# Loading a fused recurrent and attention kernel's parameters as two arrays, with a wait for each weight

## What was changed

The ten small parameter columns arrive as one array `params` of 17 columns and attention's four weights as one array `qkvo`, both issued by ScalarE; GpSimd issues no load here. `mean_w` is written by VectorE instead of loaded. The single count `loaded` becomes `params_loaded` (also counts `w_in`), `w_loaded[0]` (`w_hh`), `w_loaded[1]` (`w_ih`, `w_out`) and `late_loaded` (the group matrix and `bs`). The order of the maxima is `w_hh`, `w_ih`, `w_out` instead of `w_hh`, `w_out`, `w_ih`.

```diff
             def _(sp):
-                for dst, name in ((w_in[:], "L0_conv_w_in"), (w_hh, "L0_conv_w_hh"), (w_ih, "L0_conv_w_ih"),
-                                  (w_out, "L0_conv_w_out")):
-                    sp.dma_start(dst, d[name]).then_inc(loaded, 16)
+                for sem, dst, name in ((params_loaded, w_in[:], "L0_conv_w_in"), (w_loaded[0], w_hh, "L0_conv_w_hh"),
+                                       (w_loaded[1], w_ih, "L0_conv_w_ih"), (w_loaded[1], w_out, "L0_conv_w_out")):
+                    sp.dma_start(dst, d[name]).then_inc(sem, 16)
...
             def _(pe):
-                pe.wait_ge(qkv_loaded, 16 * 7)
-                pe.wait_ge(centred, 3)
-                pe.wait_ge(cols_ready, 2)
+                pe.wait_ge(qkv_loaded, 16)
+                pe.wait_ge(centred, 5)
+                pe.wait_ge(params_loaded, 32)
...
-                pe.wait_ge(loaded, 16 * NLOADS)
-
+                pe.wait_ge(params_loaded, 32)
+                pe.wait_ge(bound_step, 2)
                 nc.tensor.matmul(ps_y[:, 0:1], mean_w[:], ws[:]).then_inc(mean_ready, 1)
...
                 for n, (b0, b1) in enumerate(((0, EARLY), (EARLY, B))):
+                    pe.wait_ge(late_loaded, 32)
                     pe.wait_ge(moments_ready, n + 1)
...
             def _(act):
-                for dst, name in ((gb[:, 0:1], "L0_conv_gamma"), (gb[:, 1:2], "L0_conv_beta"), (b_in[:], "L0_conv_b_in"),
-                                  (b_ih[:], "L0_conv_b_ih"), (b_hh[:], "L0_conv_b_hh"), (ws[:], "L1_attn_Ws"),
-                                  (mean_w[:], "c_mean"), (b_out[:], "L0_conv_b_out"), (group_mean, "c_group_mean")):
-                    act.dma_start(dst, d[name]).then_inc(loaded, 16)
-                act.dma_start(bs[:], d["L1_attn_bs"].partition_broadcast(B)).then_inc(loaded, 16)
-                act.wait_ge(qkv_loaded, 16 * 7)
+                act.dma_start(params[:], d["params"]).then_inc(params_loaded, 16)
+                act.dma_start(spare[:, 0:4 * C], d["qkvo"]).then_inc(qkv_loaded, 16)
+                act.dma_start(group_mean, d["c_group_mean"]).then_inc(late_loaded, 16)
+                act.dma_start(bs[:], d["L1_attn_bs"].partition_broadcast(B)).then_inc(late_loaded, 16)
+                act.wait_ge(qkv_loaded, 16)
...
-                act.wait_ge(loaded, 16 * NLOADS)
+                act.wait_ge(params_loaded, 32)
                 act.wait_ge(scales_ready, 1)
...
             def _(dve):
-                dve.wait_ge(loaded, 16 * NLOADS)
+                v.memset(mean_w[:], 1.0 / C)
+                dve.wait_ge(params_loaded, 32)
...
-                for i, w in enumerate((w_hh, w_out, w_ih)):
+                for n, i, w in ((0, 0, w_hh), (1, 2, w_ih), (1, 1, w_out)):
+                    dve.wait_ge(w_loaded[n], 16 * (n + 1))
                     v.tensor_reduce(w_abs[:, 0, i:i + 1], w.rearrange("p k m -> p (k m)"), AX_X, ALU.max,
                                     apply_absolute_value=True)
...
             def _(pool):
-                for dst, name in ((w_t[:, 0, :], "L1_attn_Wq"), (w_t[:, 1, :], "L1_attn_Wk"), (w_t[:, 2, :], "L1_attn_Wv"),
-                                  (wo, "L1_attn_Wo"), (bq, "L1_attn_bq"), (bk, "L1_attn_bk"), (bv, "L1_attn_bv")):
-                    pool.dma_start(dst, d[name]).then_inc(qkv_loaded, 16)
                 nc.gpsimd.memset(halves, -0.5).then_inc(halves_ready, 1)
-                pool.wait_ge(qkv_loaded, 16 * 7)
-                nc.gpsimd.tensor_copy(bv_cols, bv.to_broadcast([C, C])).then_inc(cols_ready, 1)
-                nc.gpsimd.tensor_copy(bq_cols, bq.to_broadcast([C, C])).then_inc(cols_ready, 1)
+                pool.wait_ge(params_loaded, 32)
+                nc.gpsimd.tensor_copy(bv_cols, bv.to_broadcast([C, C])).then_inc(centred, 1)
+                nc.gpsimd.tensor_copy(bq_cols, bq.to_broadcast([C, C])).then_inc(centred, 1)
```

More of the change, by code:

```diff
@@ L97, in rnn_layer @@
         w_in = st.sb("w_in", [C, RIN])
+        params = st.sb("params", [128, 17])
+        gb, b_in, b_ih, b_hh = (params[:, i:j] for i, j in ((0, 2), (2, 4), (4, 8), (8, 12)))
+        ws, b_out, bq, bk, bv = (params[:, i:i + 1] for i in range(12, 17))
         i_hi = st.sb("i_hi", [128, KI, RH], F16)
@@ L101, in rnn_layer @@
         w_hh = w_stage[:]
-        b_in = st.sb("b_in", [128, KI])
-        b_ih = st.sb("b_ih", [128, KH])
-        b_hh = st.sb("b_hh", [128, KH])
         b_g = st.sb("b_g", [128, KH])
         stat_w = st.sb("stat_w", [C, 2, 32])
-        ws = st.sb("ws", [C, 1])
         bs = st.sb("bs", [B, 1])
@@ L129, in rnn_layer @@
         none = st.sb("none", [128, 2])
-        b_out = st.sb("b_out", [C, 1])
         gb_s = st.sb("gb_s", [C, 2])
         zeros = st.sb("zeros", [128, 512], F16)
-        gb = st.sb("gb", [C, 2])
         gb_abs = st.sb("gb_abs", [C, 2])
@@ L160, in rnn_layer @@
         wo, bv_cols, bq_cols = (spare[:, i * C:(i + 1) * C] for i in (3, 4, 5))
-        bq, bk, bv = (spare[:, i:i + 1] for i in range(6 * C, 6 * C + 3))
         w_mean = spare[:, 6 * C + 4:6 * C + 7]
@@ L185, in rnn_layer @@
         ps_w = [ps_h[0][i][:].rearrange("q g m t b -> q (g m t b)") for i in range(2)]
-        loaded = st.sem("rnn_loaded")
+        w_loaded = [st.sem(f"weights_loaded{i}") for i in range(2)]
+        params_loaded = st.sem("params_loaded")
+        late_loaded = st.sem("late_loaded")
         qkv_loaded = st.sem("qkv_loaded")
@@ L190, in rnn_layer @@
         centred = st.sem("qkv_centred")
-        cols_ready = st.sem("bias_columns_ready")
         products = st.sem("products_done")
@@ L205, in rnn_layer @@
         aggr_done = st.sem("aggr_done")
-        norm_step = st.sem("norm_step")
         moments_ready = st.sem("moments_ready")
@@ L247, in rnn_layer @@
         mem_ready = st.sem("mem_ready")
-        NLOADS = 14
         CONSTS = 6
@@ L716, in _ @@
                 v.tensor_tensor(s_in[:], s_all[:], w_scale[:, 1, 3:4], ALU.mult).then_inc(scales_ready, 1)
-                nch = Chain(dve, norm_step)
+                nch = Chain(dve, w_step, ch.n)
                 def aggregate(i):
@@ L833, in _ @@
                 nc.gpsimd.tensor_tensor(bn[:, 3:4], bn[:, 2:3], halves[:, 0:1], ALU.pow).then_inc(rstd_ready, 1)
+                pool.wait_ge(late_loaded, 32)
                 pool.wait_ge(consts_ready, CONSTS)
@@ L1755 @@
         "x": f["x"].reshape(B, C, L),
-        "L0_conv_gamma": f["L0_conv_gamma"][:, None],
-        "L0_conv_beta": f["L0_conv_beta"][:, None],
+        "params": np.concatenate([f["L0_conv_gamma"][:, None], f["L0_conv_beta"][:, None], f["L0_conv_b_in"].reshape(KI, 128).T,
+                                  f["L0_conv_b_ih"].reshape(KH, 128).T, f["L0_conv_b_hh"].reshape(KH, 128).T,
+                                  f["L1_attn_Ws"].reshape(C, 1)] + [f[k].reshape(C, 1) for k in (
+                                      "L0_conv_b_out", "L1_attn_bq", "L1_attn_bk", "L1_attn_bv")], 1),
+        "qkvo": np.concatenate([f["L1_attn_Wq"].T, f["L1_attn_Wk"].T, f["L1_attn_Wv"].T, f["L1_attn_Wo"]], 1),
         "L0_conv_w_in": f["L0_conv_w_in"].T,
-        "L0_conv_b_in": f["L0_conv_b_in"].reshape(KI, 128).T,
         "L0_conv_w_ih": rows(f["L0_conv_w_ih"].T, KI),
-        "L0_conv_b_ih": f["L0_conv_b_ih"].reshape(KH, 128).T,
         "L0_conv_w_hh": rows(f["L0_conv_w_hh"].T, KH),
-        "L0_conv_b_hh": f["L0_conv_b_hh"].reshape(KH, 128).T,
         "L0_conv_w_out": rows(f["L0_conv_w_out"].T, KH),
-        "L0_conv_b_out": f["L0_conv_b_out"][:, None],
-        "L1_attn_Ws": f["L1_attn_Ws"],
         "L1_attn_bs": f["L1_attn_bs"],
-        "L1_attn_Wq": f["L1_attn_Wq"].T,
-        "L1_attn_Wk": f["L1_attn_Wk"].T,
-        "L1_attn_Wv": f["L1_attn_Wv"].T,
-        "L1_attn_Wo": f["L1_attn_Wo"],
-        "L1_attn_bq": f["L1_attn_bq"][:, None],
-        "L1_attn_bk": f["L1_attn_bk"][:, None],
-        "L1_attn_bv": f["L1_attn_bv"][:, None],
         "L1_attn_bo": f["L1_attn_bo"][:, None],
```

## The program it belongs to

```python
def _L0_conv_ref(x, gamma, beta, w_in, b_in, w_ih, b_ih, w_hh, b_hh, w_out, b_out):
    xn = (x - mean) * jax.lax.rsqrt(var + BN_EPS)          # over batch and pixels
    xn = xn * gamma[None, :, None, None] + beta[None, :, None, None]
    seq = jnp.transpose(xn, (0, 2, 3, 1)).reshape(B, H * W, C)
    inp = tanhshrink(jnp.einsum('blc,ic->bli', seq, w_in) + b_in)
    xgate = jnp.einsum('bli,hi->blh', inp, w_ih) + b_ih + b_hh
    def step(h, xg):
        h_new = jnp.tanh(xg + h @ w_hh.T)                  # 1024 steps, one after another
        return (h_new, h_new)
    ...
    return jnp.einsum('blh,oh->blo', outputs, w_out) + b_out

x = x + _L0_conv_ref(_gn(x), ...)        # _gn: group norm, 32 groups
t = _to_tokens(x)
t = t + _L1_attn_ref(_ln_t(t), Wq, bq, Wk, bk, Wv, bv, Wo, bo, Ws, bs)   # spike-gated sparse attention
t = t + _L1_ffn_ref(_ln_t(t), ...)       # routed experts
```

## Where the time went without the edit

| What | Value |
|---|---|
| Time, median of 3 runs | 2966.62 us (2961.81 to 2968.17) |
| The profiled execution's own time | 2955.57 us |
| Its span in the trace | 2953.6 us |
| TensorE busy, over the span | 2752.6 us (93%) |
| VectorE busy | 1758.3 us (60%) |
| `bn_stats` over `x` (L748), first to last instruction | 28.14 to 71.42 us |
| First normalised tokens on GpSimd (L532) start | 79.05 us |
| The two products L592 and L595 on TensorE | 19.88 to 21.61 us |
| First issue of a chunk of `x` by SyncE (L267) | 2.60 us |

### One profiled run, no edit

The page is one execution under the profiler, slowest core; times in us unless marked ns, Lnnn a source line. Parts: engine busy times, 40 slices in busy tenths (PEclk is TensorE's granted clock), DMA queues, the critical chain, the costliest instruction groups (busy, mean ns, idle before and its releaser), DMA issues. The chain is left out here.

```text
span 2953.6 us, 152487 instructions
## 1 busy us (share of the span) xinstructions
PE 2752.6 (93%) x64289; PEld 2501.9 (85%) x64289; DVE 1758.3 (60%) x9990; ACT 2032.7 (69%) x6705; POOL 803.9 (27%) x1371
## 2 busy tenths in 40 slices
PE   1899999999999999999999999997999999898675
PEld 0799999999999999999999999995888888788332
DVE  7455555555555555555555555557777778788015
ACT  5677777777777777777777777774877888454000
POOL 3222222222222222222222222222221121232241
PEclk9999999999999999999999999998999999999677
DMA  7000000000000000000000000001100110111687
GB/s 273 4 5 5 5 5 5 5 5 5 5 5 5 5 5 5 5 5 5 5 5 4 5 5 5 5 5 47 37 30 37 37 37 16 43 40 51 226 267 307
DMA packets 63693, 115.84 MB, mean 39 GB/s; under 512 B 24768, under 2 KB 29696, under 8 KB 62880
## 3 DMA queue, kind: packets, MB, share of 16 engines
q1 hardware_dynamic: 52864, 90.18, 8.8%
q0 software_dynamic: 6624, 9.71, 0.9%
q10 hardware_dynamic: 3520, 6.20, 0.6%
HBM read 79.31 MB, written 25.30 MB: 35 GB/s over the span
## 5 line engine op out<-in xcount | busy, mean ns | idle before, releaser
L507 DVE CUSTOM_DVE_ANT_1 h_parts<-ps_ta,h_parts 128x64 f16<-128x64 f32 x1024 | 230.1, 225 | 658.7 <-ACT ps_ta L427 657.2
L425 ACT ACTIVATE h_parts<-ps_ha,z_undo 128x64 f16<-128x64 f32 x1024 | 318.5, 311 | 318.0 <-PE ps_ha L347 281.3
L347 PE MATMUL ps_ha<-h_parts,w_hi 128*128 128x32 f16 x8192 | 519.7, 177 | 0.2
L347 PE MATMUL ps_ha<-h_parts,w_lo 128*128 128x32 f16 x8192 | 514.9, 176 | 0.0
L347 PE MATMUL ps_hb<-h_parts,w_lo 128*128 128x32 f16 x8192 | 514.8, 176 | 0.0
L347 PE MATMUL ps_hb<-h_parts,w_hi 128*128 128x32 f16 x8192 | 514.6, 176 | 0.0
L347 PEld LDWEIGHTS ps_ha<-h_parts,w_hi 128*128 128x128 f16 x8192 | 395.2, 96 | 62.7 <-issue 52.3
L347 PE MATMUL ps_ha<-h_parts,w_hi_s 128*128 128x32 f16 x8192 | 368.3, 176 | 0.0
L347 PE MATMUL ps_hb<-h_parts,w_hi_s 128*128 128x32 f16 x8192 | 359.7, 176 | 0.0
L347 PEld LDWEIGHTS ps_hb<-h_parts,w_hi 128*128 128x128 f16 x8192 | 350.0, 96 | 0.0
L347 PEld LDWEIGHTS ps_ha<-h_parts,w_lo 128*128 128x128 f16 x8192 | 350.0, 96 | 0.0
(11 more groups left out here) (285 smaller groups left out, 7898.4 us busy)
## 6 DMA issues: line engine op xcount, KB each, us to landing
w<-in_w SPq DMA_DIRECT2D x32, 1024.0 KB, 8.2
r_b<-s_ln SPq DMA_DIRECT2D x32, 512.0 KB, 3.6
out_y<-x_sb SPq DMA_DIRECT2D x32, 512.0 KB, 14.5
x_sb<-in_x SPq DMA_DIRECT2D x7, 2048.0 KB, 23.6
s_wn<-wn POOLq DMA_DIRECT2D x16, 512.0 KB, 3.0
sm<-rows SPq DMA_DIRECT2D x384, 1.0 KB, 2.1
wn_c<-s_wn ACTq DMA_DIRECT2D x11, 512.0 KB, 8.9
wn_c<-s_wn SPq DMA_DIRECT2D x5, 512.0 KB, 8.4
```

Of the source, the lines that this page charges most:

```text
L347: ins = nc.tensor.matmul(ps_h[half][i][:, p, m % 2, s // 2, :], w[:, k, m * 128:(m + 1) * 128], hx[q][:, k, r, :], start=False, stop=last, ...
L425: nc.scalar.activation(h_hi[p][:, 2 * half:2 * half + 2, s, :], z, ACT.Tanh, scale=z_undo[:, 0:1]).then_inc(hi_ready[half], 1)
L507: nc.vector.tensor_tensor_reduce(h_lo[p][:, 2 * half:2 * half + 2, s, :], h[half][:], h_hi[p][:, 2 * half:2 * half + 2, s, :], H_SCALE, -3 ...
```

## Timing with the edit

New time over old: 0.9961, so close to no change.

| | Before | After |
|---|---|---|
| Median | 2961.23 us (15 runs, 2951.69 to 2970.30) | 2948.18 us (15 runs, 2943.65 to 2955.51) |
| Ratio, 95% interval | | 0.9961 (0.9948 to 0.9973) |
| Profiled execution: its own time, its span | 2955.57, 2953.6 us | 2954.35, 2952.5 us |
| First `bn_stats` | 28.14 us | 16.93 us |
| First matmul of the recurrence on `w_hi` | 92.2 us | 80.7 us |

The change is faster by 0.39%, which is 11.5 us of 2961, with an interval of 8.0 to 15.4 us. The medians differ by 13.1 us. The two profiled spans differ by only 1.1 us: the profiled execution of before lies 5.7 us under the median of its kernel's fifteen runs, that of after 6.2 us above.

The account below looks back on a forecast made before the run. VectorE was taken to bound the prologue, waiting for ScalarE's last small load. Moving bn_stats from 28.1 to 19 us gains 9 us: 2966.6 - 9 = 2957.6 us, predicted as 2957.5 us, range 2951 to 2964 us.

Parts of the forecast that it names:

- What bounds the prologue: Prologue: VectorE idles 18.59 us until ScalarE's last small load lands; starting bn_stats earlier than 28.14 us shortens the kernel equally.
- three chains: Prologue: maxima ready at 12.8 us, TensorE's bound at 15.6 us, first chunk of x at 17.2 us; TensorE's ends last.
- the maxima of the recurrent weights: VectorE in the prologue: w_out lands 8.8 us after issue at 2.1 us; with two reductions, done at 12.8 us.
- the first chunk of `x`: Loads of x in the prologue: the first chunk lands at 2.6 + 14.6 = 17.2 us.
- attention's weights through centring and TensorE's products to the bound: Prologue: landing at 8.5 us, then 5.3 and 1.7 us, bound ready at 15.6 us; first bn_stats 3.1 us later.
- The landing of that load: ScalarE's queue: attention's fused weights, second load as beta was (6.6 us), with more bytes land at 8.5 us.
- The path from the landing to the bound: Prologue: centring to the end of the products takes 5.3 us, the two products behind them 1.7 us.
- The sum itself: Prologue: bound ready at 15.6 us, plus 3.1 us to the first bn_stats, put at 19 us.
- The strongest way to the other side: Attention's one large load lands near 19.8 us, bn_stats starts near 30 us, about 2968 us; no separate chance given.
- That `x` stays ahead by under 2 us: Prologue: later chunks come about every 5.1 us, VectorE takes 5.3 us for one, so x leads by under 2 us.
- the first term of the sum: Whole kernel before the change: 2966.6 us, from which the 9 us gain was subtracted.
- The range: Whole kernel: 2951 to 2964 us, as the runs of before spread over 6 us by themselves.

## Review

### Why the prediction was right in its path and wrong in its time

**What bounds the prologue: right.** The prediction said that VectorE waits for the last of ScalarE's small loads, and that the start of `bn_stats` moves the whole kernel. Before, that load (`bs`, 0.1 KB, tenth in its queue) landed at 19.8 us and `bn_stats` started at 28.14 us; with the change it starts at 16.93 us, 11.2 us earlier, and the first matmul of the recurrence comes 11.5 us earlier, at 80.7 us instead of 92.2 us. The recurrence itself took the same 1912 us. This earlier start is the main cause of the measured 0.39% (11.5 us, interval 8.0 to 15.4 us). Two partial kernels bear it out: with the separate waits alone `bn_stats` started 7.2 us earlier and the time fell by 0.29% (0.15 to 0.43%); with the packed loads and VectorE and TensorE waiting for all of them, it started 10.4 us earlier and the time fell by 0.30% (0.16 to 0.44%). The intervals overlap with each other and with that of the whole change (0.27 to 0.52%), so the times alone don't rank them; the traces do.

**Which of three chains ends last: right.** The prediction weighed three chains: the maxima of the recurrent weights, the first chunk of `x`, and attention's weights through centring and TensorE's products to the bound. It said that the last of these ends last. In the changed kernel the maxima end at 10.95 us and VectorE then waits 2.92 us for TensorE. With that one load of 256 KB issued as four of 64 KB on GpSimd's queue, its use came 1.5 us later and `bn_stats` the same 1.5 us later. The order held by a thin margin: with TensorE's products for the bound placed ahead of attention's, `bn_stats` came only 0.5 us earlier, at 16.39 us, as GpSimd's reduction across partitions, which no chain of the prediction contained, then ended last.

**The landing of that load: mis-sized.** The prediction took `beta`, second in the old queue with 6.6 us, added something for the bytes and put the landing at 8.5 us. It landed at 7.2 us after 6.0 us of flight. The 6.6 us of `beta` were near: with this load as the second of its queue, four traces show 6.0 to 6.4 us. More than half of the 1.3 us was the 0.7 us added for the bytes, which did not show. The path from the landing to the bound was put at 5.3 + 1.7 = 7.0 us and took 6.6 us. The sum itself had a slip (8.5 + 5.3 + 1.7 is 15.5 us, not 15.6 us) and was rounded up from 18.7 to 19 us. Together 1.3 + 0.4 + 0.1 + 0.3 us make the 2.1 us between 19 us and the measured 16.93 us. So 9 us of gain were forecast for the start of `bn_stats` and 11.2 us came.

**The strongest way to the other side: fell.** It had the one large load of attention's weights land as late as the small ones had, near 19.8 us. It landed at 7.2 us. The Trainium skill ("DMA: Bandwidth & Descriptors", section on queues, rings and completion order) says that each DMA engine takes turns between the queues it has work for, a packet at a time. By that rule a load that stands second in its queue gets its turn beside the large weights, and one that stands tenth waits for the turns of those still ahead of it. The two traces agree: the second load of ScalarE's queue took 6.6 us before and 6.0 us after, the tenth 13.7 us, and before, the second to the tenth landed one after another between 7.8 and 19.8 us.

**That `x` stays ahead by under 2 us: nearly right.** The first chunk landed at 14.8 us instead of the 17.2 us taken from before, 2.1 us ahead of VectorE. With `bn_stats` brought to 14.49 us by reordering TensorE and GpSimd, it started as the first chunk landed (14.5 us), and VectorE waited 0.28 and 0.45 us for two later chunks: the margin was as thin as said.

**The time itself: wrong, outside the range of 2951 to 2964 us.** The step that failed is the first term of the sum, the time of the kernel before. The gain was subtracted from 2966.62 us, the median of three runs. Fifteen runs of the same kernel, these three among them, gave 2961.23 us, and twenty others 2957.82 us. This anchor is the larger error, 5.4 us of the 9.3 us between 2957.5 and 2948.18 us. The gain by medians, 13.1 us where the sum had 9.1, is the other 3.9 us: 2.1 us of them are the earlier start of `bn_stats`, and 1.8 us are tied to no step and lie well inside the interval of the gain. The range, too, was drawn from the 6 us over which the three runs spread; the fifteen spread over 18.6 us. The profiled execution of before had already taken 2955.57 us, 11 us under the median of the three, and the prediction gave this no weight. That the three runs came out high was chance; to hang the forecast on them was the fault.

**The single spans mislead.** The two profiled executions differ by 1.1 us. Up to the experts the changed kernel's is 12.9 us ahead, and then its experts took 137.1 us against 125.3 us. In the traces of seven kernels, these two and five variants of them, this stage took 122.8 to 137.1 us with no order by the prologue. The fifteen runs of each kernel settle it: the profiled execution of before is 5.7 us faster than its kernel's median and that of after 6.2 us slower, which makes the 11.8 us by which 1.1 us falls short of 13.1 (with rounding). So the loss belongs to the execution and not to the change.

### What to carry to other kernels

When an engine waits for a count of many loads, read the landing of each: here a load of 0.1 KB set the start, as the last of ten in its queue. Packing the small loads and splitting the wait attack the same idle time and their gains don't add, so follow the chain behind each (here the 256 KB for centring) to see which one moves it. Where a single stage varies by more than the gain, compare the marks between stages, not two spans, and subtract a forecast gain from a median of many runs (the medians of three and of fifteen runs of this kernel differed by 5.4 us, nearly half of the gain).

### What the runs showed of the hardware that was not expected

GpSimd's first reduction across partitions has a hidden start-up. In the changed kernel with the bound's products placed ahead of attention's on TensorE, the result it reduces was ready at 11.3 us, and it began at 13.81 us, 9.9 us after the last GpSimd copy had ended, with no releaser in the trace. With the copies placed behind it, it began at 11.60 us, 0.14 us after VectorE's result, so the hidden time runs from the end of the instruction ahead of it and fits in under 10.7 us there. It is not one figure: in the kernel before with the separate waits alone, where the copies ended at 11.5 us under another set of loads, the reduction began at 18.41 us, 6.9 us after them and 0.46 us after VectorE's result, so there it took at most 6.9 us. In the changed kernel, whose copies end at 3.9 us, it was hidden by some 0.5 us if it took the same 9.9 us (13.8 against 14.35 us), and before, where the result came at 25.4 us, entirely. The Trainium skill ("GPSIMD Engine Reference", section on terminology) tells of loadable kernel libraries that are brought in at run time; that would fit, but no row here shows such a load.

The time of one load on ScalarE's queue did not follow its bytes: 64 KB took 11.7 us as the seventh load before (`mean_w`) and 6.9 us as the third after (the group matrix). The 0.5 KB of `b_out`, eighth before, took 12.6 us, longer than those 64 KB.
